# Routing steps placed two to a block behind the shared expert's blocks

## The diff under test

Pieces 1 to 4 go behind blocks 1 and 2, two each. The prefix products follow block 3 in place of block 5 (both counted from 0). Pieces 6 to 14 go two at a time behind blocks 4 to 8, the last of them alone, in place of one each behind blocks 6 to 14. What each piece computes is the same, and so is everything behind it.

```diff
-        PREFIX_AT = 5
+        PREFIX_AT = 3
+        LATE = 5
+        ROUTING = {1: (1, 2), 2: (3, 4), 4: (6, 7), 5: (8, 9), 6: (10, 11), 7: (12, 13), 8: (14,)}
...
-                elif k == PREFIX_AT + 1:
+                elif k == LATE + 1:
                     prefix_copy()
                     scan(L, SA, 1)
...
-                elif k == PREFIX_AT + 9:
+                elif k == LATE + 9:
                     expert_table()
...
-                if k:
-                    routing(k)
+                for piece in ROUTING.get(k, ()):
+                    routing(piece)
```

More of the change, by code:

```diff
@@ L1697, in routing @@
                     weights()
-                elif k == PREFIX_AT + 1:
+                elif k == LATE + 1:
                     prefix_copy()
                     scan(L, SA, 1)
-                elif k == PREFIX_AT + 2:
+                elif k == LATE + 2:
                     scan(SA, SB, 2)
                     scan(SB, SA, 4)
-                elif k == PREFIX_AT + 3:
+                elif k == LATE + 3:
                     scan(SA, SB, 8)
                     scan(SB, SA, 16)
-                elif k == PREFIX_AT + 4:
+                elif k == LATE + 4:
                     places()
-                elif k == PREFIX_AT + 5:
+                elif k == LATE + 5:
                     tile_counts()
-                elif k == PREFIX_AT + 6:
+                elif k == LATE + 6:
                     tile_ends()
-                elif k == PREFIX_AT + 7:
+                elif k == LATE + 7:
                     first_slots()
                     slots(0, M1)
-                elif k == PREFIX_AT + 8:
+                elif k == LATE + 8:
                     slots(1, M2)
-                elif k == PREFIX_AT + 9:
+                elif k == LATE + 9:
                     expert_table()
```

## What the kernel has to compute

```python
scores = jnp.sqrt(jax.nn.softplus(flat @ gate_w))
routed_scores = scores + gate_bias
_, indices = jax.lax.top_k(routed_scores, K)          # K = 2 of 8 experts
weights = jnp.take_along_axis(scores, indices, axis=1)
weights = weights / jnp.clip(weights.sum(axis=-1, keepdims=True), 1e-06)
y = _expert(flat, w1s, w2s, w3s)                      # shared expert, every token
h = jax.nn.silu(gate_h) * up_h                        # routed experts
out_e = jnp.einsum('eti,eid->etd', h, w2)
routed = jnp.einsum('etd,te->td', out_e, combine)
return (y + routed).reshape(B, T, D)
```

## Where the time went without the edit

| what | value |
|---|---|
| time, median of 3 (lowest to highest) | 885.41 us (883.85 to 892.9) |
| profiled execution, its span | 889.23 us, 887.5 us |
| TensorE busy over the span | 738.8 us (83%) |
| VectorE busy over the span | 668.3 us (75%) |
| chain that ended last: TensorE, scatters (L879) | 54%, 4% of the span |
| VectorE work of one shared block (clamp, rest, product; L2019, L2012, L2032) | 0.47 us each from start to start, 1.41 together |
| shared blocks on TensorE, k from 7 on, from start to start | 2.37 us, 2.54 with a turning of rows |
| TensorE waits for rows on their way from the slots, 622 to 642 us | 6.5 us, 3 waits |

### Its profile

One profiled execution on the slowest core, in us unless ns is written; L12 is line 12 of the kernel. 1 busy time (PEld: TensorE's weight loads), 2 busy tenths in 40 slices (PEclk: granted clock), 3 DMA queues, 4 the chain that ended last, 5 costly groups with the idle time before them and its releaser, 6 DMA issues.

```text
span 887.5 us, 18945 instructions
## 1 busy us (share of the span) xinstructions
PE 738.8 (83%) x5612; PEld 463.9 (52%) x5612; DVE 668.3 (75%) x1399; ACT 432.2 (49%) x795; POOL 416.3 (47%) x468
## 2 busy tenths in 40 slices
PE   5747776867899978768588787999699999999994
PEld 5635332433467741111176675777366666666663
DVE  3878878884457769868657668966489999999994
ACT  1333335655423367767733463444255555555552
POOL 7598988781012288788730000177133333333332
PEclk9989988968979989969889859999899999999998
DMA  9644444430010034344484480022822222222221
GB/s 339 228 124 124 127 123 137 126 125 1 0 64 3 1 105 128 111 133 127 137 323 120 185 357 1 6 78 73 211 34 37 37 37 37 37 37 37 37 28 18
DMA packets 64568, 88.56 MB, mean 100 GB/s; under 512 B 12688, under 2 KB 50752, under 8 KB 63344
## 3 DMA queue, kind: packets, MB, share of 16 engines
q1 hardware_dynamic: 53744, 69.66, 24.1%
q0 software_dynamic: 9488, 14.73, 8.2%
q10 hardware_dynamic: 1264, 3.17, 0.9%
HBM read 54.23 MB, written 33.31 MB: 99 GB/s over the span
## 4 chain that ended last, share of the span: by engine, by line
PE 54%; DVE 21%; issue 8%; ACT 7%; POOL 4%; DMA 2%; SPq 1%; DVEq 1%; ACTq 0%; POOLq 0%
PE psum L1231 15%; PE psum L1250 7%; POOL slots L879 4%; PE psum L943 3%; PE psum L1240 3%; PE psum L521 2%; DVE arena_b L556 2%; PE psum L532 2%; PE psum L1139 2%; ACT arena_b L1367 2%; PE psum L1036 2%; PE psum L508 2%; PE psum L1083 2%; PE psum L1048 2%; DVE arena_b L1777 1%
## 5 line engine op out<-in xcount | busy, mean ns | idle before, releaser
L1231 PE MATMUL psum<-arena,xT 128*128 x645 | 161.8, 382 | 1.0 <-issue 1.0
L899 POOL DMA_INDIRECT out<-orow,dest x43 | 77.2, 1796 | 163.9 <-DVE orow L2061 161.4
L1538 ACT ACTIVATE arena_b<-psum 128x256 f32<-128x256 f32 x129 | 49.5, 384 | 115.0 <-PE psum L1231 114.0
L2051 DVE SCALAR_TENSOR_TENSOR arena_b<-arena_b 128x256 f16<-128x256 f32 (+1 forms) x258 | 97.8, 421 | 9.7
L823 POOL TENSOR_TENSOR hidT<-stage,scale 128x512 f16<-128x512 f32 (+1 forms) x81 | 82.4, 1018 | 39.6 <-DMA stage<-in_w 34.1
L827 POOL TENSOR_TENSOR stage<-stage,hidT 128x512 f16<-128x512 f32 (+1 forms) x81 | 92.5, 1142 | 6.3
L1231 PEld LDWEIGHTS psum<-arena,xT 128*128 128x128 f16 x645 | 61.4, 98 | 47.7 <-issue 2.6
L1250 PE MATMUL psum<-arena,hidT 128*128 x774 | 85.4, 246 | 0.8 <-DVE orow L2061 0.5
L825 POOL TENSOR_TENSOR stage<-stage,scale 128x512 f32<-128x512 f32 (+1 forms) x81 | 81.1, 1002 | 6.3
L540 ACT ACTIVATE arena_b<-arena_b,vecs 128x768 f32<-128x768 f32 x54 | 55.4, 1027 | 57.8 <-DVE arena_b L556 57.7
L1543 ACT ACTIVATE hidT<-psum 128x512 f16<-128x512 f16 x129 | 76.9, 596 | 1.3 <-PE psum L1240 1.2
(11 more groups left out here) (246 smaller groups left out, 1439.0 us busy)
## 6 DMA issues: line engine op xcount, KB each, us to landing
stage<-in_w SPq DMA_DIRECT2D x54, 256.0 KB, 2.9
arena<-parts SPq DMA_DIRECT2D x8, 1536.0 KB, 13.3
arena<-in_patches SPq DMA_DIRECT2D x18, 384.0 KB, 8.9
parts<-hidT SPq DMA_DIRECT2D x54, 128.0 KB, 2.4
parts<-stage SPq DMA_DIRECT2D x54, 128.0 KB, 2.4
stage<-in_w SPq DMA_DIRECT2D x27, 192.0 KB, 2.4
arena<-parts SPq DMA_DIRECT2D x8, 576.0 KB, 19.7
xrow<-slots SPq DMA_DIRECT2D x43, 96.0 KB, 1.9
```

The costliest lines, as they stand in the source:

```text
L899: pool.indirect_dma_start(out[:, :], bass.IndirectOffsetOnAxis(dest[:, m, 0:1], 0), orow[:, m % 2, :], None, compute_op=ALU.add).then_inc( ...
L1231: mm = pe.matmul(bank[u][:, :], xT16[:, b, k, :], w13_all[:, ds(e * 2 * W13 + w * W13 + h * 2 * HIDDEN + u * 512, 512)], start=(k, h, w) = ...
L2051: dve.scalar_tensor_tensor(out=dst, in0=sgate[:, u, :], scalar=SILU_LIMIT, in1=sup[:, u, :], op0=ALU.min, op1=ALU.mult).then_inc(hid_parts, 1)
```

## Expected

TensorE was taken as the bound from the first three turnings to the end. A shared part ending 3.3 us later, less 8 us at the handover, gave about -4.7 us: 881 us, 877 to 885 in 8 of 10 cases.

## On the chip

New time over old: 0.9952, so close to no change.

The changed kernel took 885.04 us (median of 20 runs, 879.78 to 889.52) against 889.78 us for the kernel before, measured beside it (median of 20, 883.29 to 902.22). The ratio is 0.9952, 95% interval 0.9931 to 0.9974: about 4.3 us faster. The three runs that were known when the prediction was made had a median of 885.41 us for the kernel before; twenty put it 4.4 us higher.

A forecast was written before the change was run, and what follows sets the result against it.

The forecast's parts named there:

- The sum: Whole kernel: shared part 3.3 us later, less 8 us at the handover, about -4.7 us.
- Slots earlier: VectorE, shared part: slots at 561.5 us in place of 573.0, 11.5 us earlier.
- The price: Shared part: VectorE is the bound for eight blocks on end, so the shared part ends 3.3 us later.
- The handover: Between shared and routed part: TensorE's waits and slow matmuls go, put at 8 us in the sum.
- three waits: TensorE's idle 3.5, 1.6 and 1.4 us at the first three turnings goes, 6.5 us.
- slow products: Matmuls slow after the waits (1.65 against 0.91 us for a down product) give back 1.5 to 2 us.
- The way to the other side: Rows still late and TensorE's clock lower: only the cost and a little more left, 889 us; no separate chance given.
- TensorE slowed by a lower clock: Shared part: TensorE, with longer gaps in the eight blocks, is granted a lower clock; part of the 889 us case.
- rows late through a load of weights: Handover: the rows still come late through the weight load; part of the 889 us case.
- the early stores: Handover: the out stores, which stood ahead of the third row load, are done early too; no size of their own.
- the rival that I had named, the weights: Handover: the last expert's weights still load just then and rows come late through that load; part of the 889 us case.

## Review

### Why the prediction had the move right and missed its range

**The main cause.** VectorE computes the slots, the places in DRAM for each token's row; GpSimd scatters the rows there, SyncE loads them back tile by tile, and TensorE turns (transposes) each tile ahead of its routed gate and up products. The kernel got 0.48% faster because the slots stand 11.4 us earlier, so that the token rows, and the output stores that SyncE issues between the row loads, are out of TensorE's way when it goes over to the routed tiles. The stretch from its last shared gate and up product to the second one of routed tile 1 fell from 18.5 to 9.7 us. With the scatters alone put back to their old time, and the pieces of the routing as in the change, that stretch took 17.3 us, and the kernel was slower than before (ratio 1.0039, 1.0006 to 1.0072). With the prefix products left where they were before, so that TensorE still waited (2.14 us) for VectorE to copy them out of the bank that it needed, and two pieces to a block, the gain stayed (0.9955, 0.9920 to 0.9990).

**The move was right.** The sum was 4.7 us less, rounded to 881 us from the 885.41 us then known; the ratio says 4.3 us less, the two medians 4.7. The terms:
- Slots earlier by six blocks' work on VectorE, one shared finish and its idle 2.3 us: 11.5 us forecast, 11.4 measured.
- The price, as VectorE with two pieces to a block becomes the bound for eight blocks and TensorE waits for it: 3.3 us forecast, 3.5 measured. VectorE still held up the down product of block 8, by 0.44 us, where I had let TensorE be the bound from block 7 on, so the delay there was 4.2 us; that 0.7 us of it came back, as small holdups of the kernel before at blocks 12 and 14 fell away, was not in the forecast. That the price came out so near is in part luck.
- The handover: three waits of 6.5 us and 1.5 to 2 us of slow products forecast, put down as 8 us; 8.8 measured. The rest of the kernel cost 0.4 us, forecast as nothing.

**The step that failed is the level,** the term from which the sum starts. The forecast of 881 us and its range, 877 to 885 us, were hung on a median of three runs of the kernel before, 885.41 us, though those three already spread over 9 us. Twenty runs gave 889.78: this term was 4.4 us too low, and the same move led to 885.04, just outside. The profiles show where that spread sits: ahead of the shared part, in stages that no edit touched, as VectorE's first clamp there came anywhere from 526.6 to 535.9 us. A range for an absolute time has to hold the spread of the level as well as that of the effect.

**The way to the other side** that I named, to 889 us, had two halves: TensorE slowed by a lower clock, and rows late through a load of weights. That the granted clock falls in the longer gaps of TensorE did happen: behind its wait of 2.11 us for VectorE's masks, which the prefix products read, the clock was 0.62 between 541 and 545 us, which mixes the levels of 2.4 and 1.2 GHz, and one gate and up product took 3.41 us in place of 1.79. It cost nothing, since VectorE was still at earlier work when it ended: that was at 544.18, and VectorE's clamp of the same block began at 544.22, with no idle time ahead of it. That rows come late through the load of the last expert's weights did not happen in the change, as the third row load was issued at 624.79, 0.2 us before that load began, and landed in 2.0 us.

**What I had too simply** is why the third tile's rows were late. I put the early stores down as a side effect. Moving four of the five ahead of SyncE's wait for the scatters in the kernel before, and nothing else, took 3.6 us out of the same stretch, against the 8.8 of the change (ratio 0.9954, 0.9920 to 0.9988). In the kernel before SyncE issued the third row load 9.8 us after the first turning of rows had ended. With the prefix products one block early, one piece to a block, and so the slots 4.4 us early, the first two waits were gone and the third had grown to 6.75 us: SyncE was issuing stores for 7.1 us, and the row load behind them took 8.8 us to land. With the first four stores moved ahead of SyncE's wait for the scatters as well, that wait fell to 0.98 us and the kernel took 0.9892 of the time of before (0.9845 to 0.9939). This order, one piece to a block and the prefix one block early, pays no price on VectorE: the shared part even ended 1.4 us earlier than before, where the change ends it 3.5 us later. The Trainium skill, "DMA: Bandwidth & Descriptors", section "Queues, rings and completion order", says that each DMA engine consumes the descriptors of one ring in order, and goes round robin between queue rows by packets. The times fit that, though they do not show the order of single packets: a row load took 2.0 us to land when its queue was free, 8.8 us behind stores and beside the weight load, and still 7.0 us with one store ahead, about 0.2 us behind the landing of that store.

SyncE's queue stood nearly still while the last expert's weights came in on GpSimd's: in the four microseconds from 624 us on, with the five stores waiting, SyncE's queue moved 0.01 MB and GpSimd's 1.36 MB; in the kernel before, from 627 to 631 us, 0.09 and 1.36 MB. So the rival that I had named, the weights, seems to have a part in it where rows and stores are issued as late as the weights. In the change the first row loads, the destinations and the stores are all issued between 611.8 and 619.7 us, ahead of the weight load at 625.00.

**What stays open.** The load of the destinations goes out just ahead of the stores, and a single store right behind it took 6.94 us to issue (the kernel before with four stores moved), where the stores issued earlier took 0.39 us in the median. With the change and the same stores moved, that store went out 5.3 us behind the destinations and took 0.40 us. This points to the destinations' load, but neither it nor the load of the last expert's weights was ever moved alone, so what each of the stores, the destinations and the weights costs is not shown. Whether moving the stores adds anything to the change is open too: its ratio was 0.9901 (0.9856 to 0.9946), yet the profile had the same stretches to a tenth or two of a microsecond.

### What to carry to other kernels

Moving a dependent chain forward gains only what its consumer waits for, and costs what the engine that carries it falls behind. The gain went with one distance, how far the first row load runs ahead of the last shared gate and up product's end: at 2.0 us ahead the handover took 17.4 us (10.9 with four stores out of the way), at 8.7 us ahead 9.7, and at 12.6 us no less. The cost is read apart from it, as the later end of the shared part (3.5 us). Look at what else starts at the same moment on the queue that delivers: work that isn't urgent (stores of finished chunks) can go out ahead of the wait for the urgent loads, and here that alone gave about as much as the rescheduling (0.9954, 0.9920 to 0.9988, against 0.9952) and moved nothing on VectorE. Take the level of an absolute forecast from as many runs as there are, and its spread into the range.

### What the hardware showed that was not expected

- After an idle wait of about 2 us TensorE sometimes runs one group of products at about half speed and sometimes not. The wait for the prefix copy was 2.56 us long in two executions; behind one the next gate and up product took 1.79 us, behind the other 3.17 us, with a mean granted clock of 0.60 over those 4 us, where it was 1.00 in the other. Behind waits of 2.11 and 2.14 us, in two further kernels, it took 3.41 and 1.79. The Trainium skill, "TensorE: Matmul & The Clock Gate", Part 1, describes a clock that follows how busy TensorE has lately been; these rows agree with that in kind.
- A store's issue can hold SyncE for long: five took 10.33 us in the kernel before, 7.33 us of it a single one, and 6.56 us in the change.
- Busy DMA engines need not be moving what is urgent. Between 622 and 628 us, in the kernel with the prefix one block early and one piece to a block, the DMA engines were wholly busy (share 1.12 by the profile) at 260 GB/s; 1.51 of the 1.56 MB were the last expert's weights, and 4169 packets of SyncE's queue carried 0.05 MB, the small pieces of the destinations' load above all. The stores in front of the 96 KB row load for which TensorE then waited 6.75 us had hardly begun to move.
